# Attention and feed-forward on one core: the first of a step's two output products placed between the second query and the second values

## The edit

On TensorE `output(outputs[0])` moves ahead of `values(a + 1)`, behind `query(e + 1)`; in front of it stands a wait for the maximum of unit c + 1, which read the pb banks. `output(outputs[1])` stays at the end of the step. The programs of the other engines are unchanged.

```diff
                     query(e + 1)
+                    outputs = outputs_at(m)
+                    if outputs:
+                        pe.wait_ge(max_done, c + 2)
+                        output(outputs[0])
                     if m >= 0:
                         values(a + 1)
                     if m >= -1:
                         pe.wait_ge(ql_done, e + 1)
                         max_transpose(m + 1)
-                    outputs = outputs_at(m)
-                    if outputs:
-                        output(outputs[0])
                     if outputs:
                         output(outputs[1])
```

## The program it belongs to

```python
def reference(x, ctx, mask, Wq, bq, Wk, bk, Wv, bv, Wo, bo, W_r, W_k, W_v, mu_r, mu_k):
    # cross attention
    qw = (layernorm(x) @ Wq + bq)                    # split into 16 heads of 64
    kw, vw = ctx @ Wk + bk, ctx @ Wv + bv            # 128 keys for each batch
    a = einsum('bmhd,bnhd->bhmn', qw, kw) / sqrt(64)
    a = softmax(where(mask, a, -inf), axis=-1)
    o = einsum('bhmn,bnhd->bmhd', a, vw)
    x = x + o @ Wo + bo
    # feed-forward
    y = layernorm(x)
    y_prev = shift_by_one_token(y)                   # zeros ahead of the first
    r = sigmoid((mu_r * y + (1 - mu_r) * y_prev) @ W_r)
    k = square(relu((mu_k * y + (1 - mu_k) * y_prev) @ W_k))
    return x + r * (k @ W_v)
```

## Where the time went without the edit

| | before |
|---|---|
| median of 3 runs | 1767.55 us |
| profiled execution, its own time | 1766.04 us |
| its span | 1764.2 us |
| TensorE (PE) busy | 1716.4 us (97%) |
| VectorE (DVE) busy | 1375.2 us (78%) |
| ScalarE (ACT) busy | 1085.6 us (62%) |
| GpSimd (POOL) busy | 857.2 us (49%) |
| 201 to 1199 us, PE busy | 994.76 of 998.00 us |
| 201 to 1199 us, DVE busy | 823.76 us |
| granted clock of TensorE in that stretch | 1.00 |
| PE's share of the chain that ended last | 82% |

### Profiler output for the unedited kernel

How to read it: one execution, slowest core, us unless ns; L and a number is a source line. 1 busy time by engine, 2 the same in 40 slices (tenths; PEclk the granted TensorE clock), 3 DMA queues, 4 the chain that set the end, 5 groups by cost and what they waited for, 6 DMA issues and landing times.

```text
span 1764.2 us, 23585 instructions
## 1 busy us (share of the span) xinstructions
PE 1716.4 (97%) x8752; PEld 1382.4 (78%) x8752; DVE 1375.2 (78%) x2063; ACT 1085.6 (62%) x1614; POOL 857.2 (49%) x668
## 2 busy tenths in 40 slices
PE   7789999999999999999999999998999999999999
PEld 6567887888888887888888888877788888888887
DVE  5668878888887888788788878777687687677673
ACT  5276766676677677666766776666455455555542
POOL 4236555656656565656566565643233233233332
PEclk9889999999999999999999999999999999999999
DMA  9622133243123241231342222223544444444421
GB/s 325 222 72 72 60 85 96 72 120 96 49 72 91 78 120 67 77 96 48 100 131 57 72 86 60 70 72 107 123 131 117 144 119 120 144 119 120 119 72 48
DMA packets 162658, 178.69 MB, mean 101 GB/s; under 512 B 25712, under 2 KB 95728, under 8 KB 162544
## 3 DMA queue, kind: packets, MB, share of 16 engines
q1 hardware_dynamic: 156896, 168.79, 33.5%
q10 hardware_dynamic: 5648, 8.39, 1.3%
HBM read 103.76 MB, written 73.40 MB: 100 GB/s over the span
## 4 chain that ended last, share of the span: by engine, by line
PE 82%; DVE 8%; ACT 2%; issue 1%; DMA 1%; POOL 1%; SPq 0%; DVEq 0%; ACTq 0%
PE pb L60 9%; PE pb L61 9%; PE pb L62 9%; PE pa L60 7%; PE pu L62 6%; PE pu L61 6%; PE pu L60 6%; PE pa L61 6%; PE pa L62 6%; PE pu L615 6%; PE pu L628 3%; PE pu L626 3%; PE pu L625 3%; PE pa L594 2%; DVE res L945 1%
## 5 line engine op out<-in xcount | busy, mean ns | idle before, releaser
L854 POOL TENSOR_TENSOR e_l<-e,e_h 128x512 fp32r<-128x512 f32 x256 | 323.8, 1299 | 133.7 <-ACT e_h L770 133.7
L858 POOL TENSOR_TENSOR o_l<-o,o_h 128x512 fp32r<-128x512 f32 x128 | 165.4, 1293 | 271.2 <-DVE res L945 213.4
L60 PE MATMUL pa<-x_h,wq_h 128*128 128x512 f32 x512 | 209.7, 409 | 3.8 <-DVE x_l L920 1.6
L60 PE MATMUL pb<-wo_h,o_h 128*128 128x512 f32 x504 | 202.8, 402 | 0.2 <-DVE nmax L935 0.2
L61 PE MATMUL pa<-x_l,wq_h 128*128 128x512 f32 x512 | 202.5, 396 | 0.0
L62 PE MATMUL pa<-x_h,wq_l 128*128 128x512 f32 x512 | 202.2, 395 | 0.0
L61 PE MATMUL pb<-wo_l,o_h 128*128 128x512 f32 x504 | 199.4, 396 | 0.0
L62 PE MATMUL pb<-wo_h,o_l 128*128 128x512 f32 x504 | 199.0, 395 | 0.0
L770 ACT ACTIVATE e<-pu,mask_bias 128x1024 f32<-128x1024 f32 x128 | 142.8, 1116 | 52.6 <-PE pu L615 52.6
L929 DVE SCALAR_TENSOR_TENSOR q_l<-pa,bq_col,q_h 128x512 fp32r<-128x512 f32 x128 | 96.1, 751 | 100.6 <-ACT q_h L755 98.6
L785 ACT ACTIVATE o_h<-o 128x512 fp32r<-128x512 f32 x128 | 80.1, 626 | 123.1 <-DVE o L948 122.5
(11 more groups left out here) (195 smaller groups left out, 4650.8 us busy)
## 6 DMA issues: line engine op xcount, KB each, us to landing
rows_q<-xn_scratch SPq DMA_DIRECT2D x120, 256.0 KB, 5.1
rows<-in_x_dram SPq DMA_DIRECT2D x16, 1024.0 KB, 8.1
xr<-in_x_dram SPq DMA_DIRECT2D x64, 256.0 KB, 2.7
x_scratch<-xr SPq DMA_DIRECT2D x64, 256.0 KB, 2.1
xn_scratch<-rows SPq DMA_DIRECT2D x15, 1024.0 KB, 4.3
xn_scratch<-xn SPq DMA_DIRECT2D x15, 1024.0 KB, 4.3
out_dram<-res SPq DMA_DIRECT2D x15, 1024.0 KB, 5.3
x<-x_scratch SPq DMA_DIRECT2D x12, 1024.0 KB, 8.2
```

What stands on the lines that cost most here:

```text
L60: nc.tensor.matmul(out, w_h, x_h, start=first, stop=False)
L854: nc.gpsimd.tensor_tensor(e_l[:, s % 2, h, :], e32[:, s % 2, h, :], e_h[:, s % 2, h, :], ALU.subtract).then_inc(el_done, 1)
L858: nc.gpsimd.tensor_tensor(o_l[:, s % PAIRS, :], o32[:, s % PAIRS, :], o_h[:, s % PAIRS, :], ALU.subtract).then_inc(ol_done, 1)
```

## On the chip

New time over old: 1.085, so slower.

| | before | after |
|---|---|---|
| median | 1767.21 us (4 runs) | 1917.08 us (4 runs, 1913.0 to 1924.22) |
| ratio | | 1.085, 95% interval 1.0837 to 1.0863 |
| profiled execution, its own time | 1766.04 us | 1924.22 us |
| its span | 1764.2 us | 1922.4 us |
| TensorE (PE) busy | 1716.4 us (97%) | 1785.0 us (93%) |

The kernel is slower by 149.9 us. One execution of the kernel that has the product directly behind the second values (first experiment), the only one of it with a trace, was in a slower state of the chip, 2408.34 us at a mean granted clock of 0.653; its ratio leaves that execution out.

A forecast was written before the change was run, and what follows sets the result against it. It took TensorE to bound the attention loop, with a loop through VectorE nearly as long. 60 steps x 2.1 us of stall = 126 us, and 1767.55 + 126 = 1893.5 us; predicted 1893 us, range 1868 to 1915 us.

The forecast's parts named there:

- Main cause: Attention loop: second values 2.87 us later, delaying inverse, second division, residuals and first maximum, which the next first query awaits.
- a stall of 2.1 us in each of 60 steps, 126 us, and nothing else: TensorE ahead of the next first query: maximum at 655.68 against 653.58, 2.1 us in each of 60 steps, 126 us.
- The loop has 0.5 us to spare: Ahead of the next step's first query: the first maximum ends at 653.07, the query starts at 653.58, 0.5 us spare.
- A part of the stall shows ahead of the second scores: TensorE at the second scores, which wait for the second division: part of the 2.1 us shows earlier there; no separate size.
- Nothing is earned back in the next step: Next step: TensorE's work ahead of the second values stays as long, the first division begins behind first values; no gain.
- The other engines' later work (exponentials, low parts on GpSimd) fits: Other engines in the attention loop: their later work fits into the longer step; no time added.
- The way to end not slower that it named: Second division already held back by most of 2.87 us, spare time covering the rest: 1767 us; same 0.03, faster 0.03.

The follow-up runs named there:

- first experiment: The first output product placed directly behind the second values, still ahead of the transposes of the maxima, against the kernel before: 1768.41 us, ratio 0.9997.

## Afterwards

### Why the prediction was wrong

It forecast 1893 us with an upper bound of 1915 us; 1917.08 us was measured, 2 us over the bound. The waits that it forecast were there at the size that it gave; the fall of TensorE's clock behind them was not in its sum. "The 57 steps" are the same 57 of the attention loop in each trace, from its middle.

- **Main cause, forecast rightly.** The moved output product makes the second values about 2.8 us later, and with them everything that hangs on them: ScalarE's inverse, the second division on VectorE, both residuals, the first maximum. The next step's first query waits for that maximum. With the product placed directly behind the second values the kernel took 1768.41 us against 1767.91 us, so the whole loss, 149.9 us, comes from this delay: about 127 us as waits and 23 us through the clock.
- **The step that failed: the sum, a stall of 2.1 us in each of 60 steps, 126 us, and nothing else.** The stall was of the right size: where the clock stayed full, steps grew from 17.29 to 19.40 us, by 2.11 us. The term that the sum put at nothing, without a reason, is what the idle time does to TensorE's clock: the sum took every matmul at its old pace. In 17 of 57 steps the clock fell to 1.2 GHz for 3.4 us right behind the waits, the query's matmuls went 0.43 us apart instead of 0.23 us, and the step took 20.92 us. With 4 surplus matmuls a step in the time that TensorE otherwise idles, no step of the 57 had a lowered clock and the kernel took 1894.86 us: that is the 126 us of the forecast (127 measured), and the 22 us to 1917.08 us are the term that was left out.
- **"The loop has 0.5 us to spare" ahead of the next query, held.** With half of the product moved, 1.4 us, the kernel took 1813.92 us, 46 us over before, against 150 us for the whole: a delay of 1.4 us cost 0.71 us a step, where 1.4 - 0.5 - 0.26 = 0.64 us is left after the spare time and the 0.26 us by which VectorE was free later than the inverse was ready before.
- **A part of the stall shows ahead of the second scores, held.** The idle times on record are 1.03 us there and 0.47 us ahead of the query, 65.0 and 28.6 us in all. By the starts of the matmuls 1.19 and 0.94 us are lost, 2.13 us a step, as the records of the matmuls cover the rest of the waits.
- **Nothing is earned back in the next step, held.** Each of the 40 steps at the full clock took 19.34 to 19.45 us, against 16.77 to 17.69 us before. VectorE takes its work in program order, so its idle time ahead of the second division (2.46 us) did not serve the residuals behind it. The Trainium skill says the same in "TensorE: Matmul & The Clock Gate", section "Architectural detail: the array is 16× 32×32, not 1× 128×128": ScalarE and VectorE are "strict FIFO". The trace agrees: the two residuals (1.29 us from 667.36) stood behind the division although the last matmul of the first one's product had started at 660.02. With the first residual put ahead of the division by hand the kernel took 1858.43 us.
- **The other engines' later work (exponentials, low parts on GpSimd) fits, held.** TensorE's waits have no row for the exponentials, and for GpSimd's low parts one of 0.4 us, which was there before.
- **The way to end not slower that it named**, a division already held back by other things, did not occur: every one of the 57 steps took at least 19.34 us.

In the kernel before the granted clock was 1.00 from 201 to 1199 us, where TensorE was busy 994.76 of 998.00 us. But it was lower at the start, in the first slices of the page (tenths of 40 slices of 44 us) and in two of the first steps of the loop (us; busy us and instructions of PE, PEld, DVE, ACT, POOL; granted clock; DMA share, GB/s):

```profile
PE   7789999999999999999999999998999999999999
PEclk9889999999999999999999999999999999999999
```

```profile
110.97:129.04 18.07, 15.11 (x72) 12.06 (x72) 14.72 (x18) 12.74 (x19) 7.59 (x6) 0.78 0.00 0
129.04:150.75 21.71, 21.05 (x100) 16.50 (x102) 18.68 (x30) 14.48 (x23) 15.56 (x13) 0.83 0.04 16
```

These rows were a warning that idle time can cost more than itself, though they do not say how much. The Trainium skill has such a case in "TensorE: Matmul & The Clock Gate", section "A second HAM failure mode: psum-queue depth-cycling": in a bf16 kernel TensorE idles for moments between groups of matmuls so often that its clock swings between the two levels, which costs throughput. By that rule the stalls would have to be priced above their own length, and the trace agrees: 1.52 us more in 17 of 57 steps.

### What to carry to other kernels

In a loop whose engines wait on each other across steps, count what hangs on the work behind the place of an insertion: put independent work behind the matmuls that others wait for, not ahead of them. Here 2.8 us of delay cost 2.1 us a step because only 0.5 us ahead of the query, and 0.26 us by which VectorE was late anyway, were spare. When TensorE gets new idle time in a dense loop, forecast the bare waits and a second case with the clock lowered behind them. And where an in-order engine waits, fill the time with work whose inputs are there: with the first residual ahead of the second division the changed kernel took 59 us less.

### What the runs showed of the hardware that was not expected

- Two idle times of 1.03 and 0.47 us, with TensorE starting again 2.36 us apart, were enough for a fall of the clock of a TensorE that was otherwise dense, but not each time. The waits were alike in all 57 steps (0.97 to 1.03 and 0.47 us), yet 40 of 57 stayed at 1.00 and 17 did not; in the middle of the loop it was two steps in a row out of six. With 1.2 us (the early residual), 0.6 us (the surplus matmuls) or 0.5 us (half of the product) of idle time a step it never happened in these 57 steps; only the last step of the loop, outside of them, had a granted clock of 0.91 or 0.92 in each of the three kernels. What picks the steps was not tried.
- More work made the kernel faster: 4 surplus matmuls in each of 60 steps took it from 1917.08 to 1894.86 us.
- The executions of the changed kernel scattered over 11 us (1913.0 to 1924.22); with the surplus matmuls they lay within 0.9 us (1894.34 to 1895.19). A differing number of low-clock steps would explain it. The mean granted clocks go with that: 0.972 in the execution of 1924.22 us and 0.976 to 0.977 in the other three, and 0.989 in all four with the surplus matmuls. Only one execution of the changed kernel has a trace, so the steps themselves are not shown.
